# Expert stage of a gated block written out tile by tile, with both weights of a tile copied by VectorE

### Which function is being tuned?

```python
x = x + tanh(g_xattn) * attention(layernorm(x), ctx)      # x: (4, 512, 128), ctx: (4, 77, 128), 16 heads
xs = layernorm(x).reshape(-1, 128)
weights, sel = top_k(xs @ Wg, 2)                          # 8 experts
weights = softmax(weights)
h = relu(einsum('td,edf->etf', xs, W1) + b1)              # d_ff 512
out_e = einsum('etf,efd->etd', h, W2) + b2
x = x + tanh(g_ffn) * einsum('tk,tkd->td', weights, out_e[sel, tok])
```

### What was edited?

All five engines' parts of the expert stage are written out for 39 tiles, with waits on constants. TensorE no longer loads table values: VectorE loads one value for each tile and copies W1 with its bias columns and W2 of that expert to rotating buffers of three (`w1_now`, `w2_now`; the latter lies over `prob`, which is free by then). SyncE loads one value ahead of each gather. ScalarE and GpSimd do the same operations as before, without loops; their part of the diff is left out.

```diff
+        w2_now = prob[:].rearrange("p a n -> p (a n)")[:, 0:U * KF * D].rearrange("p (u n) -> p u n", u=U)
...
-        def load_table(engine, entries, most):
+        def load_value(engine, entry, most):
             _, v = nc.values_load_multi_w_load_instructions(
-                entries, engines=[engine], min_val=0, max_val=most,
+                entry, engines=[engine], min_val=0, max_val=most,
                 skip_runtime_bounds_check_because="the table is made of clipped values")
-            return v
-        def load_experts(engine, i, c, n):
-            return load_table(engine, tile_expert[0:1, ds(i * R + c, n)], E - 1)
-        def tile(i, c):
-            return i * R + c, c % U, c % R, i + c // R
+            return v[0]
+        def tile(j):
+            return j % U, j % R, j // R
...
-            first = load_table(SP, first_row[0:1, 0:R], PADROW)
             sp.wait_ge(padded, 16 * (E + 1))
             for g in (len(PARCELS) - 2, len(PARCELS) - 1):
                 sp.wait_ge(*sent(g))
-            def load(i, c, row):
-                j, _, r, _ = tile(i, c)
-                if c >= R:
+            for j in range(NT):
+                _, r, _ = tile(j)
+                row = load_value(SP, first_row[0:1, j:j + 1], PADROW)
+                if j >= R:
                     sp.wait_ge(xt_full, j - R + 1)
                     sp.wait_ge(id_done, j - R + 1)
                 sp.dma_start(xg[:, r, :], rows_dram[ds(row, P), :]).then_inc(x_tile[r], 16)
-            for c in range(R):
-                load(0, c, first[c])
-            with sp.Fori(0, NT // R - 1) as i:
-                row = load_table(SP, first_row[0:1, ds(i * R + R, R)], PADROW)
-                for c in range(R):
-                    load(i, R + c, row[c])
-            row = load_table(SP, first_row[0:1, NT - NT % R:], PADROW)
-            for c in range(NT % R):
-                load(NT // R - 1, R + c, row[c])
...
-            def x_turn(i, c):
-                j, u, r, w = tile(i, c)
+            def x_turn(j):
+                _, r, w = tile(j)
                 pe.wait_ge(x_tile[r], 16 * (w + 1))
-                if c:
+                if j:
                     pe.wait_ge(xt_read, j)
                 pe.transpose(xt_ps, xg[:, r, 0:D], ident).then_inc(xt_full, 1)
-            def up(i, c):
-                j, u, r, w = tile(i, c)
+            def up(j):
+                u, _, _ = tile(j)
                 pe.wait_ge(xt_read, j + 1)
                 pe.wait_ge(w1_ready, j + 1)
-                if c >= U:
+                if j >= U:
                     pe.wait_ge(h_done, j - U + 1)
                 for k in range(KF):
                     mm = pe.matmul(up_ps[:, u, k * P:k * P + P], w1_now[:, u, k * P:k * P + P], xgT[:, u, :],
                                    start=True, stop=True, skip_group_check=True)
                 mm.then_inc(up_full, 1)
-            def down(i, c, ex):
-                j, u, r, w = tile(i, c)
+            def down(j):
+                u, _, _ = tile(j)
                 pe.wait_ge(h_done, j + 1)
-                if c:
+                pe.wait_ge(w2_ready, j + 1)
+                if j:
                     pe.wait_ge(y_done, j)
                 for k in range(KF):
-                    mm = pe.matmul(y_ps, hT[:, u, k * P:k * P + P], w2_sb[:, ds(ex, 1), k, :], start=k == 0, stop=k == KF - 1)
+                    mm = pe.matmul(y_ps, hT[:, u, k * P:k * P + P], w2_now[:, u, k * D:k * D + D], start=k == 0, stop=k == KF - 1)
                 mm.then_inc(dn_full, 1)
-            def step(i, c, ex, turn=True):
-                if turn:
-                    x_turn(i, c + 1)
-                up(i, c)
-                down(i, c - 1, ex)
-            pe.wait_ge(tab_done, 1)
-            pe.wait_ge(ld_e, 16 * (2 + KF))
-            x_turn(0, 0)
-            x_turn(0, 1)
-            up(0, 0)
-            ex = load_experts(PE, 0, 0, 1)
-            step(0, 1, ex[0])
-            with pe.Fori(0, NT // R) as i:
-                x_turn(i, 3)
-                up(i, 2)
-                ex = load_experts(PE, i, 1, R)
-                down(i, 1, ex[0])
-                for c in range(3, 2 + R):
-                    step(i, c, ex[c - 2])
-            i = NT // R
-            ex = load_experts(PE, i, 1, 2)
-            step(i, 2, ex[0], turn=False)
-            down(i, 2, ex[1])
+            x_turn(0)
+            for j in range(NT):
+                if j + 1 < NT:
+                    x_turn(j + 1)
+                up(j)
+                if j:
+                    down(j - 1)
+            down(NT - 1)
...
-            def weights(i, c, ex):
-                j, u, r, w = tile(i, c)
-                if c >= U:
+            def weights(j, ex):
+                u, _, _ = tile(j)
+                if j >= U:
                     dve.wait_ge(h_done, j - U + 1)
                 dve.tensor_copy(w1_now[:, u:u + 1, :], w1_sb[:, ds(ex, 1), :]).then_inc(w1_ready, 1)
-            def result(i, c, ex):
-                j, u, r, w = tile(i, c)
+                if j >= U:
+                    dve.wait_ge(dn_full, j - U + 1)
+                dve.tensor_copy(w2_now[:, u:u + 1, :], w2_sb[:, ds(ex, 1), :, :].rearrange("p e k d -> p e (k d)")).then_inc(w2_ready, 1)
+            def result(j, ex):
+                _, r, w = tile(j)
                 dve.wait_ge(dn_full, j + 1)
-                if c >= R:
+                if j >= R:
                     dve.wait_ge(y_out[r], 16 * w)
                 dve.tensor_tensor(yt[:, r, :].unsqueeze(1), y_ps.unsqueeze(1), b2_bc[:, ds(ex, 1), :], ALU.add).then_inc(y_done, 1)
-            def step(i, c, ex, ahead):
-                weights(i, c + 2, ahead)
-                result(i, c, ex)
-            ex = load_experts(DVE, 0, 0, R + 2)
-            weights(0, 0, ex[0])
-            weights(0, 1, ex[1])
-            for c in range(R):
-                step(0, c, ex[c], ex[c + 2])
-            with dve.Fori(0, NT // R - 1) as i:
-                ex = load_experts(DVE, i, R, R + 2)
-                for c in range(R, 2 * R):
-                    step(i, c, ex[c - R], ex[c - R + 2])
-            i = NT // R - 1
-            ex = load_experts(DVE, i, R, NT % R)
-            for c in range(NT % R - 2):
-                step(i, R + c, ex[c], ex[c + 2])
-            for c in range(NT % R - 2, NT % R):
-                result(i, R + c, ex[c])
+            ex = {}
+            for j in range(NT + 2):
+                if j < NT:
+                    ex[j] = load_value(DVE, tile_expert[0:1, j:j + 1], E - 1)
+                    weights(j, ex[j])
+                if j >= 2:
+                    result(j - 2, ex.pop(j - 2))
```

More of the change, by code:

```diff
@@ L197, in flamingo @@
         ld_b1 = sem("ld_b1")
-        w1_ready = sem("w1_ready")
+        w1_ready, w2_ready = sem("w1_ready"), sem("w2_ready")
         wout_done = sem("wout_done")
@@ L696, in _, with x_copy, relu @@
             act.activation(wts[:, 0, :], gap[:], ACT.Exp).then_inc(exp_w, 1)
-            def x_copy(i, c):
-                j, u, r, w = tile(i, c)
+            def x_copy(j):
+                u, _, _ = tile(j)
                 act.wait_ge(xt_full, j + 1)
-                if c >= U:
+                if j >= U:
                     act.wait_ge(up_full, j - U + 1)
                 act.activation(xgT[:, u, :], xt_ps, ACT.Copy).then_inc(xt_read, 1)
-            def relu(i, c):
-                j, u, r, w = tile(i, c)
+            def relu(j):
+                u, _, _ = tile(j)
                 act.wait_ge(up_full, j + 1)
-                if c >= U:
+                if j >= U:
                     act.wait_ge(dn_full, j - U + 1)
@@ L715, in relu @@
                 a.then_inc(h_done, 1)
[L717 to L726, removed]
-            i = NT // R - 1
-            for c in range(U, NT - R * i - 1):
-                step(i, c)
-            relu(i, NT - R * i - 1)
+            x_copy(0)
+            for j in range(NT):
+                if j + 1 < NT:
+                    x_copy(j + 1)
+                relu(j)
             act.wait_ge(wts_done, 1)
@@ L1128, in _, with ids @@
             pool.wait_ge(tab_done, 1)
-            def ids(i, c):
-                j, u, r, w = tile(i, c)
+            def ids(j):
+                _, r, w = tile(j)
                 pool.wait_ge(x_tile[r], 16 * (w + 1))
-                if c >= R:
+                if j >= R:
                     pool.wait_ge(y_out[r], 16 * w)
@@ L1137, in ids, with y_send @@
                 pool.tensor_tensor(dest[:, r:r + 1], at, cint[:, 2 * TILES:2 * TILES + 1], ALU.add).then_inc(id_done, 1)
[L1139 to L1144, removed]
+            def y_send(j):
+                _, r, _ = tile(j)
+                pool.wait_ge(id_done, j + 1)
+                pool.wait_ge(y_done, j + 1)
                 pool.reg_add(bound, last, 1)
@@ L1151, in _ @@
             pool.reg_mov(last, 2 * TOK - 2)
[L1152 to L1164, removed]
+            ids(0)
+            for j in range(NT):
+                if j + 1 < NT:
```

(2 more changed lines are left out.)

### Where does the old version spend its time?

The page is one execution under the profiler, slowest core; times in us unless marked ns, Lnnn a source line. Parts: engine busy times, 40 slices in busy tenths (PEclk is TensorE's granted clock), DMA queues, the critical chain, the costliest instruction groups (busy, mean ns, idle before and its releaser), DMA issues.

```text
span 268.5 us, 5360 instructions
## 1 busy us (share of the span) xinstructions
PE 198.6 (74%) x1487; PEld 183.3 (68%) x1488; DVE 153.9 (57%) x520; ACT 117.3 (44%) x330; POOL 121.5 (45%) x225
## 2 busy tenths in 40 slices
PE   0687999999998979888533009979896989799200
PEld 0535999889897969877421009979896989699200
DVE  2589866898998892889887710222232223222045
ACT  1243353564573442446111004755665566545143
POOL 4378006025402764056557730665755566536400
PEclk9999579999999985899855555999999999979755
DMA  6996026018002800010001422121211121100095
GB/s 180 320 326 187 2 94 141 2 48 185 6 4 96 187 22 20 0 33 20 30 30 50 128 61 53 49 62 47 69 50 56 44 69 59 51 24 39 4 298 173
DMA packets 25363, 22.27 MB, mean 83 GB/s; under 512 B 3099, under 2 KB 20721, under 8 KB 25344
## 3 DMA queue, kind: packets, MB, share of 16 engines
q1 hardware_dynamic: 21359, 17.16, 23.0%
q0 software_dynamic: 2272, 4.22, 4.6%
q10 hardware_dynamic: 1712, 0.68, 1.0%
HBM read 14.61 MB, written 7.89 MB: 84 GB/s over the span
## 4 chain that ended last, share of the span: by engine, by line
PE 53%; DVE 21%; issue 9%; DMA 6%; POOL 3%; ACT 3%; DVEq 2%; ACTq 0%; POOLq 0%; SPq 0%
PE sc_ps L557 13%; PE pt_ps L568 13%; PE o_ps L492 9%; PE pt_ps L479 4%; POOL rows_by_expert L1095 3%; DVE smax L890 3%; DVE dif L894 3%; DVEq L254 2%; DMA w_in<-in_L_xattn_Wout_dram 2%; PE sc_ps L516 2%; DVE xn L771 2%; PE pt_ps L547 2%; PE m_ps L423 2%; PE sc_ps L466 2%; PE m_ps L416 1%
## 5 line engine op out<-in xcount | busy, mean ns | idle before, releaser
L1147 POOL DMA_INDIRECT expert_results<-yt,dest x39 | 38.7, 991 | 41.1 <-DVE yt L994 26.5
L713 ACT ACTIVATE dif<-sc_ps,w_now 128x128 f32<-128x128 f32 x156 | 44.5, 368 | 29.3 <-PE sc_ps L557 29.3
L568 PE MATMUL pt_ps<-w_sb,dif 128*128 x312 | 43.3, 283 | 4.9 <-issue 4.3
L994 DVE TENSOR_TENSOR yt<-pt_ps,b_bc 128x128 f32<-128x128 f32 x39 | 11.3, 291 | 62.0 <-PE pt_ps L568 62.0
L557 PE MATMUL sc_ps<-xgT,w_now 128*128 128x128 f32 x312 | 44.2, 288 | 3.4 <-DVE w_now L986 3.3
L568 PEld LDWEIGHTS pt_ps<-w_sb,dif 128*128 128x128 f32 x312 | 39.5, 198 | 6.1 <-issue 6.1
L557 PEld LDWEIGHTS sc_ps<-xgT,w_now 128*128 128x128 f32 x312 | 40.4, 202 | 4.3 <-ACT xgT L704 3.7
L492 PE MATMUL o_ps<-vblk,pT 128*128 128x64 f32 (+1 forms) x320 | 41.5, 290 | 0.0
L492 PEld LDWEIGHTS o_ps<-vblk,pT 128*128 128x128 f32 (+1 forms) x320 | 41.1, 210 | 0.0
L1095 POOL DMA_INDIRECT rows_by_expert<-rows,slot x24 | 23.8, 992 | 34.6 <-DVE slot L881 27.2
L657 ACT ACTIVATE pT<-pt_ps 128x512 f32<-128x512 f32 (+1 forms) x48 | 21.9, 489 | 27.7 <-PE pt_ps L479 26.9
(11 more groups left out here) (141 smaller groups left out, 263.7 us busy)
## 6 DMA issues: line engine op xcount, KB each, us to landing
q_rows<-q_parts_dram SPq DMA_DIRECT2D x12, 256.0 KB, 4.5
xg<-rows_by_expert SPq DMA_DIRECT2D x39, 64.5 KB, 1.8
w_sb<-in_L_ffn_W_dram SPq DMA_DIRECT2D x1, 2048.0 KB, 11.5
w_sb<-in_L_ffn_W_dram SPq DMA_DIRECT2D x4, 512.0 KB, 9.9
kblk<-expert_results SPq DMA_DIRECT2D x4, 512.0 KB, 5.4
q_parts_dram<-q_parts SPq DMA_DIRECT2D x3, 512.0 KB, 2.8
x_sb<-in_x_dram SPq DMA_DIRECT2D x4, 256.0 KB, 6.2
out_dram<-x_sb SPq DMA_DIRECT2D x4, 256.0 KB, 2.5
```

Source lines behind the costliest of these rows:

```text
L568: mm = pe.matmul(y_ps, hT[:, u, k * P:k * P + P], w2_sb[:, ds(ex, 1), k, :], start=k == 0, stop=k == KF - 1)
L713: a = act.activation(hT[:, u, k * P:k * P + P], up_ps[:, u, k * P:k * P + P], ACT.Relu, bias=w1_now[:, u, F + k:F + k + 1])
L1147: pool.indirect_dma_start(out=y_dram, out_offset=bass.IndirectOffsetOnAxis(ap=dest[:, r:r + 1], axis=0), in_=yt[:, r, :], in_offset=None, ...
```

### How fast was the old version?

| what | value |
|---|---|
| time, median of three | 266.87 us |
| span of the profiled execution | 268.5 us |
| TensorE busy | 198.6 us, 74% |
| VectorE busy | 153.9 us, 57% |
| ScalarE busy | 117.3 us, 44% |
| GpSimd busy | 121.5 us, 45% |
| first and last matmul of the expert stage start | 160.5 and about 251 us |
| chain that ended last, by engine | PE 53%, DVE 21%, issue 9%, DMA 6% |
| granted TensorE clock, 170 to 230 us | 1.00 |
| granted TensorE clock, 160 to 170 us and 230 to 240 us | 0.66 and 0.83 |

### What happened to the run time?

Faster: a run takes 4.9% less time than it did.

The changed kernel took 251.95 us (median of four executions, 251.0 to 253.98). The kernel before took 267.75 us on the same chip (median of four, 263.72 to 269.07). The ratio is 0.951, with a 95% interval of 0.945 to 0.957: the change makes the kernel 4 to 6% faster.

What follows compares the result with a forecast made beforehand. TensorE was taken to bound the expert stage. Stalls of 8.3 us plus 2 us of clock, less 0.6 us for SyncE, gave about 10 us gained: 258 us from 266.87 us, range 253 to 265 us.

Steps and rivals of the forecast that it cites:

- What bounds the stage: Expert stage: TensorE sets the pace, one `down` every 1.89 us, 74 us for 39 tiles, yet the stage lasts 91 us.
- The stalls, 8.3 us: Loop ends on TensorE: `up` idle 3.4 us, mostly for VectorE's late copy, `down` 4.9 us, mostly for its table load; removed.
- The clock, 2 us: TensorE's clock fell to 0.83 between 230 and 240 us behind a stall; without the stall about 2 us come back.
- SyncE's later load, 0.6 us lost: SyncE loads its first value after its waits instead of ahead, delaying the first gather by about 0.6 us.
- VectorE's margin of 0.2 us: VectorE's 1.27 us idle per tile, after a 0.42 us copy and a 0.63 us value load, leaves about 0.2 us.
- the fear that it would set the pace: VectorE, per tile: if restarting after the load costs 0.3 us more, a tile takes about 2.0 us, losing 4 us.
- The way to a slower kernel: Each VectorE load costs 0.92 us plus 0.27 restart: 2.3 us a tile, kernel 269 us; slower by over 2%: chance 0.10.

### Why was the prediction right in direction and too small in size?

**The main cause.** The kernel became faster because TensorE and VectorE no longer stop in the expert stage to load a table of six or eight values into registers. Such a load took 1.48 us on TensorE's sequencer and up to 1.9 us on VectorE's, and it stopped the stage at each turn of six tiles: twelve tiles took 26.6 us instead of 22.75 us. With the loops of all five engines kept, VectorE's long loads split into short ones and TensorE's left out (W2 copied by VectorE; SyncE still loading six values a turn), the kernel took 252.56 us beside 265.83 us, a ratio of 0.952, where the changed kernel has 0.951. Writing the stage out is not what gave the gain: alone it took the kernel to 258.5 us beside 264.9 us, a ratio of 0.985, and twelve tiles to 25.35 us. By the timelines VectorE and TensorE could then begin a long load about 0.4 us earlier.

**What bounds the stage: right.** TensorE was said to set the pace with 1.89 us a tile. After the change one `down` (the multiplication with W2) follows another after 1.90 us, and TensorE is busy in all of each ten microseconds from 170 to 230 us. The chain of waits of the changed kernel runs through GpSimd here, whose own sum in a tile is also 0.99 + 0.20 + 0.68 us, about 1.9 us. GpSimd keeps up, however: its scatter starts 1.16 us behind VectorE's addition at the first tile and 1.13 us at the last but two, and the last scatters follow one another after 1.78 and 1.71 us.

**The stalls, 8.3 us: the cause right, the size too small.** This is the term that was mis-sized. It was added up from the idle time ahead of `up` (the multiplication with W1), 3.4 us, and of `down`, 4.9 us. Of that, 0.7 us stood ahead of the very last `down`, and 0.6 us of it is still there after the change. On the other side the idle time leaves two things out. The matmul group behind a stall is longer (1.13 or 1.15 us instead of 1.06 us). And without a stall a group starts before the one ahead of it has ended: in the changed kernel a `down` of 1.06 us from 190.15 us is followed by TensorE's next matmul at 191.05 us, and a stall loses these 0.16 us too. Counted from one `down` to the twelfth after it, two turns cost 3.82 us, and a turn with a long load of both engines costs 2.45 us by itself (4.35 us from one `down` to the next instead of 1.90 us). The five turns, three of them of that kind, cost 3.82 + 3.82 + 2.45, about 10 us. Of this, 1.2 us in two turns went with the loops alone, which the forecast had not told apart from the loads.

**The clock, 2 us: the size nearly right, the cause not shown.** The kernel before had a granted clock of 0.83 from 230 to 240 us. The group of eight matmuls behind the stall at 234 us took 1.74 us instead of 1.06 us, and two tiles from its start took 5.5 us instead of 3.8 us, which is 1.7 us. The changed kernel has a granted clock of 1.00 from 170 to 230 us. That a stall brings the clock down is not shown: behind the other four stalls of the kernel before it stayed at 1.00, and so it did from 170 to 240 us in the kernel that was only written out, stalls and all. The 1.7 us may be luck of this execution.

**SyncE's later load, 0.6 us lost: wrong.** SyncE loads its first value behind its waits instead of ahead of them. This load of one value took 0.27 us, and from the last scatter's issue to the first turned tile it was 4.83 us after and 4.72 us before: 0.1 us lost.

**VectorE's margin of 0.2 us: the sum right, a price wrong.** With a second copy and a load in each tile, VectorE was to keep only 0.2 us of its 1.27 us of waiting. The forecast took 0.63 us for the load, the shortest in the trace, which was one of eight values. A single value takes 0.30 us. VectorE still waits 0.65 us for TensorE in each tile, and the fear that it would set the pace, which had moved the forecast up, had no ground. The way to a slower kernel, which needed 0.92 us for each load, fell with it. The Trainium skill, in "DMA: Bandwidth & Descriptors", section "Latency and other measured facts", gives a floor of about 600 ns for a `tensor_load`. The trace does not agree: 39 loads on VectorE had a median of 0.304 us and 39 on SyncE one of 0.270 us.

**What was left out.** In the profiled executions 11.8 of 16.3 us lie between the first and the last `down`; 4.6 us lie ahead of them, in the attention, where the execution of before had ten microseconds at a granted clock of 0.56. No part of the forecast spoke of that, and it is not an effect of the change that any run shows. The runs of the kernel before beside the experiments had medians of 264.9 and 265.83 us, and the kernels whose twelve tiles are as short as those of the changed one have ratios of 0.947 and 0.955 to them, which is 12 to 14 us. With the stalls at about 10 us, the clock at 1.7 us and 0.1 us lost to SyncE, the forecast's own terms come to about 11.6 us, where it had about 10.

### What carries over to other kernels?

Look for loads of tables into registers by the sequencer's rows, and compare their length with the work queued ahead of them. Here a load of 0.30 us ahead of each `down`, behind the eight matmuls of `up`, cost nothing, one of 1.48 us in the same place cost 0.5 to 0.7 us, and one of 1.9 us on VectorE stopped TensorE for about 1.0 us. SyncE's loads of up to 1.3 us cost nothing, as TensorE waited for no tile after the first two. Split a long load into loads of one value next to their use before writing a loop out or moving an operand; here TensorE could even keep reading W2 in place. Count a stall from one repeated instruction to the same one later, over a whole period, since idle rows alone gave 8.3 us where about 10 us were lost.

### What did the runs show of the hardware?

**A load of eight values has two lengths.** VectorE's loads of eight entries took 1.88, 0.63, 1.90, 0.67 and 1.91 us in the turns of the kernel before, in this order (a first one ahead of the stage took 0.92 us). The entries are four bytes wide, and the loads start at entries 6, 12, 18, 24 and 30, so at bytes 24, 48, 72, 96 and 120 of the table: the short ones start at a multiple of 16 bytes. SyncE's loads of six entries of the other table start at the same entries and took 1.28, 0.74, 1.28, 0.72 and 1.28 us. VectorE's loads of eight in the kernel with only its loops written out took 0.60 and 1.86 us in the same order. That the start address is the cause is an inference; it was not tried apart, and it cannot be the whole of it, since VectorE's last load, of three entries from byte 144, took 0.81 us. TensorE's loads of six entries, which start at entries 1, 7, 13 and so on, took about 1.48 us each.

**A value costs 0.24 to 0.27 us in the long loads**: 1.90 us for eight, 1.48 us for six, 0.81 us for VectorE's last load, of three. The Trainium skill, in "Runtime: NRT & Kernel Launch", section "Instruction fetch mechanics", gives about 200 ns for each register in a load from HBM. The tables here are on the chip, written by VectorE. The long loads of the trace still come near it, the short ones (0.63 us for eight, 0.08 us each) do not.

**Loops of six tiles cost nothing where TensorE and VectorE have no long load at their turn**: 22.75 us for twelve tiles with four engines in loops, the same as written out. In the kernel before, a turn put the start of VectorE's and TensorE's long loads about 0.4 us later than the written-out stage has it. The Trainium skill, in "Runtime: NRT & Kernel Launch", section "Instruction fetch mechanics", says that a taken branch whose target is outside the current window of two pages stalls until the page is fetched, and that this is one reason why kernels prefer to be written out. No run here shows whether any of the 0.4 us is such a fetch.
